# Moving seven of ScalarE's passes among the 32 steps of a two-layer kernel's first layer

## The diff under test

Three sorts of moves, and nothing computed differently. The tangent of each gate/up pair follows its products by one step where it was two, and the fourth pair of products goes from step 8 to 9. The copy of `h0_t` goes from step 14 to 13, which puts it ahead of the copy of `on_t`; the tangent of `moe` goes from step 10 to 12. The tangent of the feed-forward's output goes from step 24 to 27; the transposes of `xn1` go from 25 to 26, and their copy from 27 to 28.

```diff
-        GATE_UP_AT = (2, 4, 6, 8)
+        GATE_UP_AT = (2, 4, 6, 9)
...
-                        if m == 25 and prev is not None:
+                        if m == 26 and prev is not None:
                             pe.wait_ge(s.s0_done, 1)
...
-                        if m == 14 and nxt is not None:
+                        if m == 13 and nxt is not None:
                             act.wait_ge(s.h0_turned, 1)
                             act.activation(h0_t[:], bank[6], ACT.Identity, scale=ln_wb[:, 0:1], bias=ln_wb[:, 1:2]).then_inc(s.h0_t_done, 1)
-                        if m == 10 and prev is not None:
+                        if m == 12 and prev is not None:
                             act.wait_ge(s.gathered, 16 * TT)
                             act.activation(tanh0[:], moe[:], ACT.Tanh, scale=0.5).then_inc(s.tanh_done, 1)
-                        if m - 2 in GATE_UP_AT and prev2 is not None:
-                            i = GATE_UP_AT.index(m - 2)
+                        if m - 1 in GATE_UP_AT and prev2 is not None:
+                            i = GATE_UP_AT.index(m - 1)
                             act.wait_ge(s.gu_done, i + 1)
...
-                        if m == 27 and prev is not None:
+                        if m == 28 and prev is not None:
                             act.wait_ge(s.xn1_turned, 1)
...
-                        if m == 24 and prev2 is not None:
+                        if m == 27 and prev2 is not None:
                             act.wait_ge(s.down_done, 1)
                             act.activation(ffn[:], bank[6], ACT.Tanh, scale=0.5).then_inc(s.dtanh_done, 1)
```

## The computation

```python
# x: (8, 512, 128) float32
xn = layernorm(x)
s = L0_attn(xn)             # see below
g = silu(L0_ffn(xn))        # top-1 mixture of 8 experts, 128 -> 512 -> 128
x = x + s * g
xn = layernorm(x)
s = L1_attn(xn)             # segments of 64 tokens with a compressive memory, 16 heads
g = silu(L1_ffn(xn))        # h = silu(gate) * up, 352 wide, blockwise FP4 inputs, then down
x = x + s * g

def L0_attn(x):             # per batch element: 512 tokens, 16 heads of 8
    h = layernorm(x) * ln_w + ln_b
    q, k, v = split(h @ qkv_w.T + qkv_b)
    q, k = q / norm(q), k / norm(k)
    p = softmax(q @ k.T * sqrt(8))
    return x + (p @ v) @ out_w.T + out_b
```

## The kernel as it stood

| | |
|---|---|
| Times, 3 runs | 1426.99, 1433.48, 1434.24 us, median 1433.48 |
| The profiled execution | 1429.5 us, its span 1427.8 us |
| TensorE, VectorE, ScalarE, GpSimd busy | 81%, 63%, 59%, 23% of the span |
| Stage with all four elements, 502 to 560 us: busy | TensorE 49.06, VectorE 44.36, ScalarE 43.87 us |
| ScalarE's longest wait in it | 3.1 us, and 6.9 us in 3 times, for the products by the values, before the copy of `o_sb` |
| Mean ScalarE pass: exponential, gate/up tangent | 1030, 462 ns |
| Mean ScalarE pass: `h0_t`, `on_t`, `tanh0`, last tangent, `xn1_t` | 784, 590, 650, 591, 626 ns |

### Profiler output for the unedited kernel

How to read it: one execution, slowest core, us unless ns; L and a number is a source line. 1 busy time by engine, 2 the same in 40 slices (tenths; PEclk the granted TensorE clock), 3 DMA queues, 4 the chain that set the end, 5 groups by cost and what they waited for, 6 DMA issues and landing times. The chain is left out here.

```text
span 1427.8 us, 35069 instructions
## 1 busy us (share of the span) xinstructions
PE 1159.6 (81%) x14065; PEld 707.1 (50%) x14065; DVE 902.2 (63%) x2181; ACT 842.5 (59%) x1369; POOL 332.1 (23%) x300
## 2 busy tenths in 40 slices
PE   6539888377797988978866689999999999989876
PEld 5326677122232333323334356666666666666565
DVE  6770141332677866878746458787868787868764
ACT  1204333187777777777741257676767676767653
POOL 3007100102112011110110013333333333333343
PEclk9999999598899899999985799999999999999998
DMA  9201201000000000000000032222222222222210
GB/s 279 74 0 43 75 28 37 1 0 15 8 8 14 0 14 9 5 14 0 15 15 0 22 97 66 65 65 62 64 62 64 58 65 65 65 65 65 56 30 7
DMA packets 120064, 60.64 MB, mean 42 GB/s; under 512 B 77577, under 2 KB 108659, under 8 KB 119921
## 3 DMA queue, kind: packets, MB, share of 16 engines
q1 hardware_dynamic: 117872, 54.92, 13.8%
q0 software_dynamic: 2048, 3.71, 0.9%
HBM read 33.53 MB, written 25.56 MB: 41 GB/s over the span
## 5 line engine op out<-in xcount | busy, mean ns | idle before, releaser
L964 ACT ACTIVATE probs<-ps 128x1024 f32<-128x1024 f32 x256 | 252.9, 1030 | 23.6 <-PE ps L804 23.0
L818 PE MATMUL ps<-probs,v_aug 128*32 128x512 f32 x1024 | 147.8, 651 | 1.4 <-ACT probs L964 1.1
L804 PE MATMUL ps<-qk_t 32*128 32x512 f16 x512 | 97.4, 404 | 44.1 <-ACT probs L964 41.1
L1573 POOL TENSOR_TENSOR att<-att,att_mem 128x512 f32<-128x512 f32 x56 | 71.4, 1275 | 245.3 <-DVE att_mem L1637 245.3
L1567 POOL TENSOR_TENSOR att<-att_dot,one_less_gate 128x512 f32<-128x512 f32 x64 | 84.0, 1312 | 129.0 <-DVE att_dot L1619 129.0
L804 PEld LDWEIGHTS ps<-qk_t 32*128 32x128 f16 x512 | 23.2, 91 | 182.7 <-ACT probs L964 110.3
L497 ACT ACTIVATE x<-ps,b_t 128x512 f32<-128x512 f32 (+2 forms) x88 | 50.3, 585 | 99.2 <-PE ps L443 98.0
L1514 ACT ACTIVATE prob<-prob 128x512 f32<-128x512 f32 x64 | 40.4, 631 | 115.8 <-DVE prob L1608 115.8
L1503 ACT ACTIVATE att_t<-ps 64x256 f32<-64x256 f32 x256 | 96.5, 377 | 13.5 <-PE ps L1422 8.8
L1494 ACT ACTIVATE k_t<-ps 128x512 f32<-128x512 f32 x64 | 67.0, 1046 | 31.2 <-PE ps L1335 30.8
L831 PE MATMUL ps<-wgu_t,xq_t 128*128 128x352 f32 x128 | 55.1, 560 | 23.1 <-DVE ffn_h L1059 21.1
(11 more groups left out here) (276 smaller groups left out, 2528.1 us busy)
## 6 DMA issues: line engine op xcount, KB each, us to landing
vd<-v_stage SPq DMA_DIRECT2D x64, 256.0 KB, 2.0
v_rows<-vd SPq DMA_DIRECT2D x256, 64.0 KB, 2.5
xs<-zeros SPq DMA_DIRECT2D x1, 2240.0 KB, 11.0
rows<-xs SPq DMA_DIRECT2D x7, 320.0 KB, 6.3
ys<-rows SPq DMA_DIRECT2D x7, 320.0 KB, 2.5
x<-in_L_attn_x SPq DMA_DIRECT2D x8, 256.0 KB, 4.3
x_b<-in_L_attn_x SPq DMA_DIRECT2D x8, 256.0 KB, 2.8
out<-x_all SPq DMA_DIRECT2D x32, 64.0 KB, 1.7
```

Source lines behind the costliest of these rows:

```text
L804: mm = pe.matmul(bank[2 * (m % 2) + k], qk_t[rows_j, g, 1, kb * P:(kb + 1) * P], qk_t[rows_j, g, 0, :], start=True, stop=True)
L818: mm = pe.matmul(bank[4][32 * j:32 * j + 32, :], v_aug[:, kb, g * HG + j, :], probs0[:, (m - 1 + j // 2) % 4, j % 2 * TOK:(j % 2 + 1) * TO ...
L964: act.activation(probs0[:, m % 4, :], ps[:, 2 * (m % 2):2 * (m % 2) + 2, :].rearrange("p a n -> p (a n)"), ACT.Exp, scale=SCALE0).then_inc ...
L1573: g.tensor_tensor(att[:, m % 2], att[:, m % 2], att_mem[:], ALU.add).then_inc(a.att_done, 1)
```

## Expected

It took a full stage to be bound by the hand-over between TensorE and ScalarE. 6 x 0.6 + 5 x 1.0 - 6 x 0.3 = 6.8 us on 1433.48 gave about 1440.0 us, range 1427 to 1448.

## Timing with the edit

Change in run time: +2.4%.

The changed kernel took 1464.62 us (median of 4, 1464.36 to 1465.78) against 1431.39 us for the kernel before in the same comparison: ratio 1.0239, 95% interval 1.022 to 1.0259. The profiled execution's span went from 1427.8 to 1462.8 us, 35.0 us more.

The account below looks back on a forecast made before the run.

Parts of the forecast that it names:

- the change removes no work; it moves passes, so only waits can change: Whole stage: the premise that passes only change places, so that any gain or loss must come from waits.
- The direct terms: Per stage: gate/up gain of 0.3 us, `h0_t` loss of 0.6 us, loss at the end of 1.0 us.
- Gate/up pairs: Around step 8: TensorE's 1.86 us wait vanishes, early tangents cost 0.2 us each; gain about 0.3 us in six stages.
- `h0_t` ahead of `on_t`: Step 13: ScalarE waits and copies `h0_t` first, so `on_t` and the projection slip; loss 0.6 us in six stages.
- The tangent of the feed-forward's output behind exponential 27: Stage end: VectorE's finish starts later, `xq` and its transposes slip; loss 1.0 us in five stages.
- fastest case: Step 8's 1.86 us return whole and TensorE runs ahead: 2 us less in six stages, 1422 us.

## Looking back

### Why the prediction was wrong

The forecast was 1440.0 us, in a range of 1427 to 1448, as the likeliest case a loss of 6.8 us; measured were 1464.62 us, a loss of 33 us.

**The main cause is TensorE's granted clock, not the moved waits.** In a full stage of the changed kernel the clock averages 0.60 in the first 12.7 us and 0.57 in 4 us behind step 9; the kernel before has 1.00 in both places and its one low stretch at the end of the stage, 0.84 over 11 us. The same four products take 2.63 us instead of 1.45. With four spare products per stage put into the last steps of the changed kernel and nothing else altered, the kernel took 1442.74 us, 21.9 us less with more work. In the profiled execution, the shortest of four with 1434.10 us, the low stretches vanished from four of five full stages, and these fell from 64.84 to 59.9 us or less. The same spare products in the kernel before made it 16.5 us slower (1448.88 against 1432.40), so they are no gain by themselves.

Over the seven stages from the second with attention on, the mean granted clock is 0.95 of 398.48 us before and 0.90 of 431.28 us after. (1 - 0.90) x 431.28 - (1 - 0.95) x 398.48 = 23 us is an estimate of what the clock took of the 32.8 us that these stages lost. The means are rounded, which leaves some 4 us either way; those of the whole spans, 0.922 of 1462.8 us and 0.937 of 1427.8 us, give 24 us in the same way.

**Where the sentence failed: "the change removes no work; it moves passes, so only waits can change".** The forecast moved the rows of before to new places with their durations unchanged. The durations of TensorE's rows are those of the clock that it was granted, and that clock depends on the waits that were being moved. TensorE's busy time rose by 21.7 us with the same 14065 products; a sum of waits can't hold this.

**The direct terms were sound, though small.** They are judged in one full stage, with the excess of the slow products taken off.
- Gate/up pairs: forecast a gain of 0.3 us a stage, as TensorE's 1.86 us wait for the third `h` vanished, the early tangents cost 0.2 us each and the fourth products came a step later. The wait did vanish; waits of 0.15, 0.24, 0.16 and 1.09 us for exponentials stand in the same steps. At the exponential of step 12 the gain is 0.21 us. Two stages at the full clock say the same: 59.00 us with only the end of the stage changed, 58.79 us with the end and the gate/up group.
- `h0_t` ahead of `on_t`: forecast 0.6 us a stage. ScalarE waited 0.79 us for the transposes of `h0`, and the projection slipped by 0.71 us.
- The tangent of the feed-forward's output behind exponential 27: forecast 1.0 us. VectorE's finish waited 2.13 us for it, `xq` was late, TensorE waited 1.26 us, and the stage ended 1.17 us later. The kernel before had a low stretch of its own there, so the moves by themselves cost somewhat more: a stage at the full clock takes 58.79 us with the end and the gate/up group changed, 58.15 us with the middle and the gate/up group, so the end costs 0.64 us more than the middle's 0.71, an estimate of 1.35.
- Together 1.7 us in a full stage (1.9 with that estimate), against 1.3 forecast, while the stage lost 6.7. The other 5.06 us are the low clock, a term that the sum did not have.

**No single group carries the loss.** With the end of the stage put back the kernel took 1436.11 us; with the gate/up group put back 1443.70; with `h0_t` and the tangent of `moe` put back 1445.10. Each of them returns 19.5 to 28.5 us, and in each the low stretches are shorter or fewer. The gate/up group shows best that this isn't its direct effect: directly it gains 0.21 us a stage, and still the kernel is 20.9 us faster without it. The strongest is the end of the stage: changed alone in the kernel before, it cost 16.0 us (1448.44 against 1432.40) for a direct delay of about 6 (1.17 in each of five stages). It leaves TensorE waiting 4.5 us in the last steps instead of 1.8, right before the 2.1 us without products around the barrier, and TensorE is busy for 7.97 of the last 13.16 us instead of 9.07 of 10.95, with some of the 9.07 at the low clock.

The Trainium skill describes such a course ("TensorE: Matmul & The Clock Gate"). Its section "A second HAM failure mode: psum-queue depth-cycling", where HAM is the part of the chip that sets TensorE's clock, tells of a kernel in which short waits are enough: "the PE micro-idles between MM groups frequently enough that HAM oscillates". Its section "HAM oscillation — how this bites in real kernels" tells of a loop that, by a longer wait in each round, pays for the low clock in every round. The trace agrees in both: no wait of TensorE in the last steps is over 1.3 us, and four full stages in a row take 64.83 to 64.85 us, each with its low stretches at the same two places.

**The range** of 21 us came from direct terms and their slack. It had no case in which the clock changes; the kernel before alone shows one stage of 60.68 us among 58.1 us ones, longer by low stretches near step 9 and at the end, which was a sign that 2.6 us a stage hang on it. Its own fastest case, 1422 us, lay outside the range too, 5 us below 1427.

**What stays open:** which of the waits in the last steps tips the clock, and why low stretches turn up behind step 9 even when the start of the stage runs at the full clock. The runs show that the end of the stage is enough by itself to bring on the slow starts, and that work in it takes them away. They give no rule for the amount, and they don't tell the waits in the last steps from the 2.1 us around the barrier, as the last of the spare products shortened those too, to 1.42 us.

### What to carry to other kernels

Before a wait is moved in a kernel in which TensorE waits often and briefly, read the granted clock by windows of one loop round: where it is already at half speed somewhere in a round, durations are not constants, and the range needs a case in which the low stretch moves or grows. Be wary of gathering waits of TensorE next to a barrier. A pass that VectorE needs for TensorE's last inputs of a stage belongs early: at step 24 it put the next exponential back by about 0.5 us, at step 27 it put the end of the stage back by 1.17. If a schedule change costs several times what its waits add up to, compare TensorE's busy time for the same instruction count first.

### What the runs showed of the hardware beyond expectation

- The low stretch comes late and lasts: the added waits lie in the last 13 us of the changed stage, all at a granted clock of 1.00, then come 2.1 us without products around the barrier, and the clock is low in the next stage (0.60), though TensorE is busy for 10.46 of its first 12.7 us.
- Costs don't add. The end of the stage alone 16.0 us, the other two groups alone 6.4 us, all three 33.2 us.
- More TensorE work can help or harm: the same four products a stage won 21.9 us in one schedule and lost 16.5 us in the other.
- One binary's executions scatter by the clock as well. The kernel with only the end of the stage changed ran from 1441.60 us at a mean clock of 0.936 to 1454.61 us at 0.924.
